# Latent-attention stage: ACT and DVE take each slot's results in the slot in which PE makes them

## The chip, the cores and the metric

One core of a Trainium2 chip runs the whole program. The metric is the device time of one execution in microseconds (us). Engines: PE (TensorE, matrix products; its weight loads are listed as PEld), ACT (ScalarE), DVE (VectorE), POOL (GpSimd) and SP (SyncE, which here only issues DMAs). Each engine works through its own list of instructions in order; semaphores tie the lists together.

## The reference, cut to what matters

The input x is 16 batches of 256 tokens of 128 numbers. Three blocks follow each other, each on a layer-normed x:

```
x = x + 0.5 * ffn(layernorm(x))     # latent attention (16 heads of 8), then 4 experts, one per token
x = x + attn(layernorm(x))          # 8 heads of 64 with one shared key and value head
x = x + 0.5 * ffn(layernorm(x))     # the same ffn again

# the latent attention inside ffn, per batch (t = 256 tokens):
q = rope(rmsnorm(x) @ Wq.T)                    # 16 heads of 8
latent = layernorm(rmsnorm(x) @ Wdkv.T)        # 64 numbers a token
k, v = rope(latent @ Wuk.T), latent @ Wuv.T
out = softmax(causal(q k / sqrt(8))) v  @ Wo.T
```

## The kernel before, in words

The program runs five phases in turn: latent attention (`mla_phase`), experts (`moe_phase`), the 8-head attention (`mqa_phase`), then latent attention and experts again. Only `mla_phase` is touched by the change, and it runs twice.

`mla_phase` is a pipeline written out by hand: no planner orders it. A loop over i runs from -5 to 17, and each pass has six **slots** p = 0 to 5. In pass i the scores and exponentials are those of batch i, while smaller work of batches i-2 to i+5 stands in the same slots: normalisation, projections, and the output of earlier batches. `ok(b)` leaves out batches that don't exist, so that passes -5 to -1 are a run-up and passes 12 to 17 a run-down; in passes 0 to 11 every slot is full.

In one slot PE does, in this order: transposed scores of batch i (`transposed_scores`, L687, into two banks `st`), plain scores of batch i+1 or i+2 (`plain_scores`, L704 and the causal mask L709, into three banks `mxp`, used only for the row maxima), then one or two **turns**, then in slots 0, 1, 4 and 5 the products with the values (`value_products`, L726, into one bank `ov`).

A turn is one small product of the chain. All turns share two accumulator banks, A and B, so a turn may start only when the result that lay in its bank before has been taken (`TURN_BEFORE`, a wait on `S.taken`). `TURNS` gives for each slot the bank, the kind and the offset of the batch: slot 0 makes v (A) and out_t (B); slot 1 latent_t (B) and wo (A); slot 2 max_t (A) and k (B); slot 3 head_t0 (B) and un_t (A); slot 4 latent (B) and q (A); slot 5 head_t1 (B). ACT takes v, out_t, latent_t, max_t's high part, un_t and latent. DVE takes wo (`add_out`, L581), q and k (`rotary_products`, L553), the heads (`norm_heads`, L560 and L563) and max_t's low part (`lower_maxima`, L586).

ACT in slot p: the first exponential (`exponential`, L446), then `others(i, p)`, then the second exponential. `others` mostly takes what PE made in the slot before: out_t and v, made in slot 0, are copied in slot 1; un_t, made in slot 3, in slot 4; products with the values also one slot later. PE's transposed scores of the next slot wait for both exponentials of this one.

DVE in slot p: in slots 0, 2, 3 and 5 first a result that PE made in the slot before (second heads, wo, k, q), then the two row maxima of this slot (`maximum`, L573), then the rest: `norm_latents` in slot 0, `norm_rows` (which makes un) in slot 2, `lower_maxima` in slot 3, the first heads and `row_stats` in slot 4, `latent_stats` in slot 5.

POOL turns, splits and masks: `rotate` adds the two halves of q or k, `lower` makes the low part, `causal` (L410) masks two units of exponentials a slot. SP sends for each batch five DMAs of q, two of the maxima and four of k into `stack`, from which the scores read.

Of the kernel before, what the change touches and what calls it, by code (L numbers as in the profile page):

```python
# [17 lines left out]
KT = SEQ // P  # L18
# [18 lines left out]
def due(count):  # L37

    return max(count, 0) if is_int(count) else count
# [208 lines left out]
def mla_phase(nc, T, S, base, L=None, A=None):  # L248
# [3 lines left out]
    with tiles:  # L252
# [42 lines left out]
        def n(b):  # L295
            return b + (base + 1)
# [5 lines left out]
        def group(b, o):  # L302

            return (b + base) * GRP + (o + 1)
# [59 lines left out]
        def _(pool):  # L364
# [50 lines left out]
            for i in range(FIRST_I, LAST_I + 1):  # L415
                for p in range(PAIRS_T):
                    if p == 0 and ok(i + 3):
                        latent_factors(i + 3)
                    if p == 0 and ok(i + 4):
                        row_factors(i + 4)  # L420
                    if p == 1 and ok(i + 3):
                        lower(i + 3, "q")
                    if p == 3 and ok(i + 3):
                        rotate(i + 3, "k")
                    if p == 4 and ok(i + 3):
                        lower(i + 3, "k")
                    if p == 5 and ok(i + 4):
                        rotate(i + 4, "q")
                    if ok(i):
                        causal(i, 2 * p)  # L430
                        causal(i, 2 * p + 1)
                    if p in (1, 3) and ok(i + 4):
                        norm_rows(i + 4, (1, 3).index(p))

        @block.scalar
        def _(act):
            def copy_out(kind, b, dst, src, func=ACT.Copy, **kw):
                act.wait_ge(S.turn[kind], n(b))
                act.activation(dst, src, func, **kw).then_inc(S.taken[kind], 1)

            def exponential(b, u):
                p, j = divmod(u, 2)
                act.wait_ge(S.st_full[j], (b + base) * PAIRS_T + (p + 1))
                last = b - (1 if u < RING else 0)
                act.wait_ge(S.ov_full, due(group(last, 2 * (p // 3) + j)))
                act.activation(pr[:, u % RING, :], st[u % NST][:, :], ACT.Exp, scale=MSCALE).then_inc(S.exp, 1)  # L446

            def upper(b, kind):
                act.wait_ge(S.rot[kind], n(b))
                if n(b) > 1:  # L450
                    act.wait_ge(S.sent[kind][(b - 1) % 2], sent(b - 1, Q_DMAS if kind == "q" else K_DMAS))
                act.activation(parts[kind][:, 0, :], rot[kind][:, :], ACT.Copy).then_inc(S.hi[kind], 1)

            def take_products(b, o):
                act.wait_ge(S.ov_full, group(b, o))
                act.wait_ge(S.turn["head_t1"], due(n(b - 2)))
                g = 2 * (o % 2) + o // 2
                act.activation(ot[:, b % 2, g, :], ov[:, 0:SEQ], ACT.Copy).then_inc(S.ov_taken, 1)  # L458

            def others(i, p):  # L460
                if p == 0:
                    if ok(i + 3):
                        upper(i + 3, "q")
                    if ok(i - 1):
                        take_products(i - 1, 1)
                if p == 1:
                    if ok(i):
                        act.wait_ge(S.ov_full, due(group(i - 2, GRP - 1)))
                        copy_out("v", i, va[i % 2][:, :, :, 0:MD],
                                 misc["v"][:, 0:SEQ].rearrange("p (k h d) -> p k h d", k=KT, h=MH))  # L470
                    if ok(i - 2):
                        act.wait_ge(S.turn["wo"], due(n(i - 3)))
                        copy_out("out_t", i - 2, onT[:, :], misc["out_t"][:, 0:SEQ])
                    if ok(i - 1):
                        take_products(i - 1, 2)
                if p == 2:
                    if ok(i + 3):
                        act.wait_ge(S.turn["k"], due(n(i + 3 - LATS)))
                        act.wait_ge(S.turn["v"], due(n(i + 3 - LATS)))
                        copy_out("latent_t", i + 3, latT[(i + 3) % LATS][:, :], misc["latent_t"][0:LAT, 0:SEQ],  # L480
                                 ACT.Identity, scale=T.ln_g[:, 0:1], bias=T.ln_b[:, 0:1])
                    if ok(i - 1):
                        take_products(i - 1, 3)
                if p == 3 and ok(i + 1):
                    act.wait_ge(S.turn["max_t"], n(i + 1))
                    act.wait_ge(S.maxrow, due(n(i) * MAX_DMAS))
                    act.activation(mt_hi[:, :], misc["max_t"][0:MH, 0:SEQ], ACT.Copy).then_inc(S.mt_hi, 1)
                if p == 4:
                    if ok(i + 4):
                        act.wait_ge(S.turn["q"], due(n(i + 3)))  # L490
                        copy_out("un_t", i + 4, unT[:, :], misc["un_t"][:, 0:SEQ], scale=T.norm1[:, 0:1])
                    if ok(i + 3):
                        upper(i + 3, "k")
                if p == 5:
                    if ok(i + 4):
                        act.wait_ge(S.latn, due(n(i + 3)))
                        copy_out("latent", i + 4, lat[:, :, :].rearrange("p k c -> p (k c)"),
                                 misc["latent"][:, 0:KT * LAT])
                    if ok(i):
                        take_products(i, 0)  # L500

            for i in range(FIRST_I, LAST_I + 1):
                for p in range(PAIRS_T):
                    if L and i in (1, 3) and p < SLICES:
                        upper_slice(act, T, L, i // 2, p)
                    if ok(i):
                        exponential(i, 2 * p)
                    others(i, p)
                    if ok(i):
                        exponential(i, 2 * p + 1)  # L510

        @block.vector
        def _(dve):
# [42 lines left out]
            def norm_heads(b, k):  # L556
                kind = f"head_t{k}"
                heads = misc[kind][:, :].rearrange("p (h c) -> p h c", c=MW)
                dve.wait_ge(S.turn[kind], n(b))
                dve.reciprocal(rec[:, k, :], heads[:, :, MD]).then_inc(S.recip[k], 1)  # L560
                dve.wait_ge(S.recip[k], n(b))
                dve.wait_ge(S.turn["out_t"], due(n(b - 1)))
                dve.tensor_tensor(on[:, k, :, :], heads[:, :, 0:MD],  # L563
                                  rec[:, k, :].unsqueeze(2).to_broadcast([P, MH, MD]), ALU.mult)\
                    .then_inc(S.taken[kind], 1)
# [17 lines left out]
            def lower_maxima(b):  # L583
# [2 lines left out]
                dve.tensor_tensor(mt_lo[:, :], misc["max_t"][0:MH, 0:SEQ], mt_hi[:, :].bitcast(F32),  # L586
                                  ALU.subtract).then_inc(S.taken["max_t"], 1)

            for i in range(FIRST_I, LAST_I + 1):
                for p in range(PAIRS_T):  # L590
                    if L and i in (1, 3) and p >= PAIRS_T - SLICES:
                        lower_slice(dve, T, L, i // 2, p - (PAIRS_T - SLICES))
                    if p == 0 and ok(i - 2):
                        norm_heads(i - 2, 1)
                    if p == 2 and ok(i - 2):
                        add_out(i - 2)
                    if p == 3 and ok(i + 3):
                        rotary_products("k", i + 3)
                    if p == 5 and ok(i + 4):
                        rotary_products("q", i + 4)  # L600
                    off, pp = plain_at(p)
                    if ok(i + off):
                        maximum(i + off, 2 * pp)
                        maximum(i + off, 2 * pp + 1)
                    if p == 0 and ok(i + 3):
                        norm_latents(i + 3)
                    if p == 2 and ok(i + 4):
                        norm_rows(i + 4)
                    if p == 3 and ok(i + 1):
                        lower_maxima(i + 1)  # L610
                    if p == 4 and ok(i - 1):
                        norm_heads(i - 1, 0)
                    if p == 4 and ok(i + 5):
                        if L and i + 5 == X_FIRST:
                            dve.wait_ge(L.x, 16)
                        row_stats(i + 5)
                    if p == 5 and ok(i + 4):
                        latent_stats(i + 4)
# [1058 lines left out]
```

## Time and profile before

| | |
|---|---|
| median of 3 runs | 1599.58 us (1599.28 to 1602.37) |
| the profiled execution | 1593.37 us, its span 1591.6 us |
| busy over the span | PE 1349.2 us (85%), DVE 1116.4 (70%), POOL 864.8 (54%), ACT 825.9 (52%) |
| mean granted clock of PE | 0.927 of full speed |
| first latent stage | from about 11 to 387 us; its batch 0 begins at 61.8, batch 12 at 320.2 |
| second latent stage | from about 974 to 1354 us; its batch 0 begins at 1025.3, batch 12 at 1290.9 |

All times in the rows are us from the start of the span unless marked ns. The granted clock is the share of full speed that the chip gives PE: 1.00 is 2.4 GHz, 0.5 is 1.2 GHz, and a value between is a mean over a stretch in which both occurred. A busy share is a mean over stages with different limits; what a change in one stage is worth has to be read in that stage.

### The profile page before, as it was taken

The page shows a single profiled execution, that of the slowest core. Times are in us where ns is not written, and L with a number is a line of the kernel's source. Part 1 is how long each engine was busy: PE and PEld are TensorE (multiplying, and loading weights), DVE is VectorE, ACT ScalarE, POOL GpSimd, SP SyncE. Part 2 cuts the span into 40 slices and gives each one's busy share as a digit, 9 for nine tenths or more (in the row PEclk, how much of TensorE's full clock was granted, in tenths as well). Part 3 has the DMA queues.
Part 4 walks back from the last instruction along what each step waited for, and adds up shares of the span by engine and source line. Part 5 has one row for each costly group of instructions (what it writes and reads, how often), then busy time and mean ns, then how long its engine had stood idle before and what let it go on. Part 6 is the DMA issues. An engine that isn't in the chain of part 4 may idle for free. (4 is left out here: it accounts for less than half of the span.)

```text
span 1591.6 us, 30425 instructions
## 1 busy us (share of the span) xinstructions
PE 1349.2 (85%) x9792; PEld 978.1 (61%) x9792; DVE 1116.4 (70%) x2688; ACT 825.9 (52%) x1993; POOL 864.8 (54%) x1215
## 2 busy tenths in 40 slices
PE   3888888896999997888989884888888888799998
PEld 2555555564777776766777663555555555577776
DVE  4667555562788886899999984655555563588886
ACT  1355444453555555777777772243444455355555
POOL 5566555542777674344344344555555543476775
PEclk9899988897999999999999997687898898899999
DMA  5222221210000000000000001221212120000000
GB/s 160 72 76 53 56 53 51 54 30 2 1 1 1 1 0 1 2 1 1 0 0 0 0 2 28 70 58 44 56 45 57 48 53 3 1 8 14 7 13 14
DMA packets 46136, 45.10 MB, mean 28 GB/s; under 512 B 4608, under 2 KB 44736, under 8 KB 45760
## 3 DMA queue, kind: packets, MB, share of 16 engines
q1 hardware_dynamic: 46016, 43.58, 10.1%
q8 instruction: 65, 1.06, 0.3%
q14 instruction: 55, 0.45, 0.1%
HBM read 5.82 MB, written 2.10 MB: 5 GB/s over the span
## 5 line engine op out<-in xcount | busy, mean ns | idle before, releaser
L446 ACT ACTIVATE mla_pr<-mla_st 128x512 f32<-128x512 f32 x384 | 228.9, 598 | 337.0 <-PE mla_st L687 337.0
L573 DVE TENSOR_REDUCE mla_mx<-mla_mxp 128x2 f32<-128x512 f32 (+1 forms) x384 | 246.9, 684 | 185.2 <-PE mla_mxp L709 184.6
L893 POOL TENSOR_TENSOR moe_h_lo<-moe_h,moe_h_hi 128x512 fp32r<-128x512 f32 x192 | 257.7, 1355 | 99.2 <-ACT moe_h_hi L917 97.7
L410 POOL TENSOR_SCALAR_AFFINE_SELECT mla_pr<-mla_pr 128x256 f32<-128x256 f32 (+1 forms) x384 | 182.6, 485 | 144.8 <-ACT mla_pr L446 142.2
L917 ACT ACTIVATE moe_h_hi<-moe_h 128x512 fp32r<-128x512 f32 x256 | 161.7, 631 | 184.3 <-DVE moe_h L1007 181.7
L1007 DVE TENSOR_SCALAR moe_h<-moe_hp,weights 128x512 f32<-128x512 f32 x192 | 142.0, 746 | 54.9 <-PE moe_hp L1044 53.9
L726 PE MATMUL mla_ov<-mla_pr,va 128*32 128x256 f32 (+1 forms) x2048 | 127.2, 373 | 2.7 <-ACT mla_ot L458 2.2
L687 PE MATMUL mla_st<-stack 64*128 64x256 f32 (+1 forms) x1024 | 121.0, 331 | 9.6 <-ACT mla_pr L446 8.9
L1308 ACT ACTIVATE mqa_pr<-mqa_s,mqa_nmax 128x256 f32<-128x256 f32 x256 | 118.4, 472 | 14.3 <-DVE mqa_nmax L1389 13.2
L1398 DVE TENSOR_SCALAR mqa_pr<-mqa_pr,mqa_recs 128x256 f32<-128x256 f32 x256 | 111.0, 475 | 4.5
L687 PEld LDWEIGHTS mla_st<-stack 64*128 64x128 f32 x1024 | 84.0, 205 | 47.0 <-issue 30.8
L1482 PE MATMUL mqa_ptp<-ident,mqa_pr 128*128 128x128 f32 x512 | 81.2, 281 | 37.1 <-DVE mqa_pt L1240 32.5
L704 PE MATMUL mla_mxp<-stack 64*128 64x256 f32 (+1 forms) x1024 | 108.9, 299 | 3.6 <-DVE mla_mx L573 3.6
L1040 PE MATMUL moe_hp<-moe_x_hi,w_lo 128*128 128x512 f32 x256 | 108.1, 422 | 0.0
L1059 PE MATMUL moe_yp<-moe_h_lo,w_hi 128*128 128x512 f32 x256 | 103.3, 403 | 2.1 <-POOL moe_h_lo L893 1.7
L1041 PE MATMUL moe_hp<-moe_x_hi,w_hi 128*128 128x512 f32 x256 | 102.7, 401 | 0.0
L1044 PE MATMUL moe_hp<-moe_x_lo,w_hi 128*128 128x512 f32 x256 | 102.0, 398 | 0.0
L1056 PE MATMUL moe_yp<-moe_h_hi,w_lo 128*128 128x512 f32 x256 | 101.5, 396 | 0.0
L1057 PE MATMUL moe_yp<-moe_h_hi,w_hi 128*128 128x512 f32 x256 | 100.8, 394 | 0.0
L1482 PEld LDWEIGHTS mqa_ptp<-ident,mqa_pr 128*128 128x128 f32 x512 | 56.2, 141 | 70.7 <-DVE mqa_pr L1398 45.8
L726 PEld LDWEIGHTS mla_ov<-mla_pr,va 128*32 128x32 f32 x2048 | 58.4, 120 | 65.9 <-issue 38.0
L1281 POOL TENSOR_TENSOR mqa_qst<-mqa_q_all,mqa_qst 64x512 fp32r<-64x512 f32 x64 | 81.3, 1271 | 29.0 <-ACT mqa_q_all L1320 28.9
(151 smaller groups left out, 3134.9 us busy)
## 6 DMA issues: line engine op xcount, KB each, us to landing
stack<-mla_parts_q SPq DMA_DIRECT2D x128, 128.0 KB
stack<-mla_parts_k SPq DMA_DIRECT2D x128, 128.0 KB, 2.4
U<-in_w SPq DMA_DIRECT2D x2, 1024.0 KB, 8.1
out<-X SPq DMA_DIRECT2D x8, 256.0 KB, 2.3
stack<-stack SPq DMA_DIRECT2D x32, 32.0 KB
weights<-in_weights SPq DMA_DIRECT2D x1, 877.5 KB, 8.5
X<-in_x SPq DMA_DIRECT2D x1, 512.0 KB, 4.2
stack<-mla_mt_hi SPq DMA_DIRECT2D x32, 16.0 KB
```

Of the source, the lines that this page charges most:

```text
L410: pool.affine_select(out=view, in_=view, compare_op=ALU.is_ge, fill=0.0, base=0, pattern=[[0, view.shape[1]], [1, P]], channel_multiplier=-1)\
L446: act.activation(pr[:, u % RING, :], st[u % NST][:, :], ACT.Exp, scale=MSCALE).then_inc(S.exp, 1)
L573: dve.tensor_reduce(mx[:, b % 2, t, HH * j + h:HH * j + h + nh], mxp[u % NMX][:, :].rearrange("p (h k) -> p h k", h=nh), AX.X, ALU.max, ne ...
L687: ins = pe.matmul(st[(2 * p + j) % NST][:, m * size:(m + 1) * size], keys(b % BUFS, j, h, t0, P), queries(b % BUFS, j, h, t0, size), start ...
L704: pe.matmul(banks[j][:, m * size:(m + 1) * size], queries(b % BUFS, j, h + m, t * P, P), keys(b % BUFS, j, h + m, 0, size), start=(m == 0) ...
L726: ins = pe.matmul(ov[MW * m:MW * (m + 1), kt * P:SEQ], va[b % 2][:, kt, h, :], pr[:, u % RING, at:at + size], start=(kt == 0), stop=(kt == ...
L893: pool.tensor_tensor(h_lo[r][:, :], h[r][:, :], h_hi[r][:, :].bitcast(F32), ALU.subtract)\
L917: act.activation(h_hi[r][:, :], h[r][:, :], ACT.Copy).then_inc(S.h_hi[r], 1)
L1007: dve.tensor_scalar(h[r][:, :], hp[r][:, :], T.b1[:, q:q + 1], 0.0, ALU.add, ALU.max)\
L1308: ins = act.activation(pr[:, h % PR4, t, :], sp_[s][:, t * SEQ:(t + 1) * SEQ], ACT.Exp, bias=nmax[:, h, t:t + 1], accum_out=sums[:, h, t:t ...
L1398: ins = dve.tensor_scalar(pr[:, h % PR4, t, :], pr[:, h % PR4, t, :], recs[:, h, t:t + 1], None, ALU.mult)
L1482: ins = pe.transpose(ptp[:, at:at + P], pr[:, h % PR4, t, kt * P:(kt + 1) * P], T.ident[:, :])
```

## The change

ACT now does both exponentials of a slot first, then takes that same slot's turn results in the order of `TURNS`, then that slot's product with the values. The conversion of q to its high part moves from slot 0 to the end of slot 5 of the pass before, that of k from slot 4 to the end of slot 3. DVE does the two maxima of a slot first and then takes that same slot's turn results; `norm_rows` moves from slot 2 to slot 1, and q is taken before `row_stats` rather than after it. POOL makes the low part of q in slot 0 rather than slot 1. PE's list and SP's list are untouched.

```diff
@@ POOL
-                    if p == 1 and ok(i + 3):
+                    if p == 0 and ok(i + 3):
                         lower(i + 3, "q")
@@ ACT
-            def others(i, p):
...
+            def take_turn(kind, b):
+                src = misc[kind]
+                if kind == "v":
+                    act.wait_ge(S.ov_full, due(group(b - 2, GRP - 1)))
+                    copy_out("v", b, va[b % 2][:, :, :, 0:MD],
+                             src[:, 0:SEQ].rearrange("p (k h d) -> p k h d", k=KT, h=MH))
+                if kind == "out_t":
+                    act.wait_ge(S.turn["wo"], due(n(b - 1)))
+                    copy_out("out_t", b, onT[:, :], src[:, 0:SEQ])
...
             for i in range(FIRST_I, LAST_I + 1):
                 for p in range(PAIRS_T):
                     if ok(i):
                         exponential(i, 2 * p)
-                    others(i, p)
-                    if ok(i):
                         exponential(i, 2 * p + 1)
+                    for _, kind, off in TURNS[p]:
+                        if ok(i + off):
+                            take_turn(kind, i + off)
+                    if p in VALUE_SLOTS:
+                        off, o = VALUE_SLOTS[p]
+                        if ok(i + off):
+                            take_products(i + off, o)
+                    if p == 5 and ok(i + 4):
+                        upper(i + 4, "q")
+                    if p == 3 and ok(i + 3):
+                        upper(i + 3, "k")
@@ DVE
+            def take_turn(kind, b):
+                if kind == "wo":
+                    add_out(b)
+                if kind in ("q", "k"):
+                    rotary_products(kind, b)
+                if kind == "max_t":
+                    lower_maxima(b)
+                if kind in ("head_t0", "head_t1"):
+                    norm_heads(b, int(kind[-1]))
...
-                    if p == 0 and ok(i - 2):
-                        norm_heads(i - 2, 1)
-                    if p == 2 and ok(i - 2):
-                        add_out(i - 2)
-                    if p == 3 and ok(i + 3):
-                        rotary_products("k", i + 3)
-                    if p == 5 and ok(i + 4):
-                        rotary_products("q", i + 4)
                     off, pp = plain_at(p)
                     if ok(i + off):
                         maximum(i + off, 2 * pp)
                         maximum(i + off, 2 * pp + 1)
+                    for _, kind, off in TURNS[p]:
+                        if ok(i + off):
+                            take_turn(kind, i + off)
                     if p == 0 and ok(i + 3):
                         norm_latents(i + 3)
-                    if p == 2 and ok(i + 4):
+                    if p == 1 and ok(i + 4):
                         norm_rows(i + 4)
-                    if p == 3 and ok(i + 1):
-                        lower_maxima(i + 1)
-                    if p == 4 and ok(i - 1):
-                        norm_heads(i - 1, 0)
```

## Rows read from the trace of the kernel before

**Rows 1.** Stretches: length, busy per engine, granted clock, DMA share, GB/s.

```profile
61.80:320.19 258.39, 216.29 (x2064) 141.25 (x2064) 158.11 (x387) 122.46 (x291) 149.82 (x277) 0.90 0.22 57
320.19:387.00 66.81, 54.62 (x616) 35.44 (x612) 28.76 (x61) 36.36 (x83) 25.94 (x53) 0.94 0.07 19
1025.30:1290.90 265.60, 224.80 (x2064) 146.28 (x2064) 155.05 (x380) 118.34 (x283) 148.52 (x278) 0.87 0.20 52
1290.90:1354.00 63.10, 54.41 (x602) 34.91 (x599) 27.06 (x56) 35.75 (x82) 25.81 (x52) 0.89 0.07 20
```

**Rows 2.** Waits of PE, 61.8 to 320.19: total, times, longest.

```profile
PE mla_miscB L635 <- DVE mla_on L563: 19.4, 11, 1.8
PE mla_miscA L631 <- DVE mla_mt_lo L586: 11.0, 12, 1.5
PE mla_miscB L645 <- ACT mla_onT L439: 6.7, 10, 0.7
...
PE mla_miscB L645 <- DVE mla_latn L546: 0.2, 1, 0.2
```

**Rows 3.** Waits of PE, 1025.3 to 1290.9: the third and the last.

```profile
PE mla_miscB L645 <- ACT mla_onT L439: 6.8, 10, 0.7
...
PE mla_miscB L635 <- ACT mla_unT L439: 0.2, 1, 0.2
```

**Rows 4.** Waits of PE in the run-downs, first row of each stage.

```profile
PE mla_st L687 <- ACT mla_pr L446: 4.6, 6, 1.4
...
PE mla_st L687 <- ACT mla_pr L446: 4.0, 5, 1.5
```

**Rows 5.** Stretches of one batch by slot, and batch 12 (last); columns as Rows 1.

```profile
275.24:278.02 2.78, 2.78 (x36) 1.78 (x32) 2.49 (x9) 1.66 (x4) 2.14 (x6) 1.00 0.03 8
278.02:281.33 3.31, 2.63 (x36) 1.73 (x32) 1.72 (x3) 1.92 (x5) 2.88 (x7) 1.00 0.21 52
281.33:283.87 2.54, 2.52 (x27) 1.89 (x24) 1.07 (x2) 1.79 (x4) 1.06 (x2) 1.00 0.47 130
283.87:287.40 3.53, 2.64 (x24) 1.67 (x22) 3.10 (x7) 1.33 (x3) 2.50 (x5) 1.00 0.03 9
287.40:290.20 2.80, 1.06 (x11) 0.64 (x10) 1.78 (x5) 1.75 (x4) 1.29 (x3) 1.00 0.02 6
290.20:294.13 3.93, 3.91 (x24) 2.43 (x24) 1.30 (x5) 0.00 (x0) 0.84 (x3) 0.57 0.51 133
294.13:297.00 2.87, 2.63 (x38) 1.69 (x34) 1.63 (x5) 1.53 (x4) 1.61 (x3) 1.00 0.05 11
319.65:334.78 15.13, 14.27 (x170) 9.75 (x166) 11.44 (x25) 9.44 (x22) 8.39 (x18) 1.00 0.23 59
```

**Rows 6.** Timeline of slots 3 and 4: start, length, instruction, idle before and releaser.

```profile
262.15 0.68 DVE L553 TENSOR_TENSOR mla_turned_k<-mla_miscB,latent_weights 128x512 f32<-128x512 f32 x1
...
262.75 1.27 DVE L573 TENSOR_REDUCE mla_mx<-mla_mxp 128x4 f32<-128x512 f32 x2
...
263.94 0.40 DVE L586 TENSOR_TENSOR mla_mt_lo<-mla_miscA,mla_mt_hi 16x256 fp32r<-16x256 f32 x1
...
264.40 0.44 PE L631 MATMUL mla_miscA<-ident,mla_un 128*128 128x128 f32 x2 [0.86 <-DVE mla_mt_lo L586]
...
266.65 0.72 POOL L400 TENSOR_TENSOR mla_parts_k<-mla_rot_k,mla_parts_k 128x256 fp32r<-128x256 f32 x1 [1.51 <-ACT mla_parts_k L452]
...
267.45 0.47 DVE L517 BATCH_NORM_STATS2 mla_st<-X 128x6 f32<-128x128 f32 x2
...
267.59 1.12 PE L635 MATMUL mla_miscB<-latent_weights,mla_unT 128*128 128x64 f32 x4 [1.76 <-DVE mla_on L563]
267.96 0.25 DVE L521 BATCH_NORM_AGGREGATE mla_mv<-mla_st 128x2 f32<-128x6 f32 x2
...
268.50 2.02 PE L640 MATMUL mla_miscA<-mla_unT,latent_weights 128*128 128x256 f32 x4
```

**Rows 7.** Waits of ACT, 144.12 to 320.19: total, times, longest.

```profile
ACT mla_pr L446 <- PE mla_st L687: 96.3, 48, 6.0
```

More of the change, by code:

```diff
@@ L458, in take_products @@
                 act.activation(ot[:, b % 2, g, :], ov[:, 0:SEQ], ACT.Copy).then_inc(S.ov_taken, 1)
-            def others(i, p):
[L461 to L466, printed above, removed]
-                    if ok(i):
[L468 to L483, printed above, removed]
-                if p == 3 and ok(i + 1):
[L485 to L500, printed above, removed]
@@ new lines, in take_turn @@
+            def take_turn(kind, b):
[7 more added lines that the diff above has]
+                    copy_out("out_t", b, onT[:, :], src[:, 0:SEQ])
+                if kind == "latent_t":
+                    act.wait_ge(S.turn["k"], due(n(b - LATS)))
+                    act.wait_ge(S.turn["v"], due(n(b - LATS)))
+                    copy_out("latent_t", b, latT[b % LATS][:, :], src[0:LAT, 0:SEQ],
+                             ACT.Identity, scale=T.ln_g[:, 0:1], bias=T.ln_b[:, 0:1])
+                if kind == "max_t":
+                    act.wait_ge(S.turn["max_t"], n(b))
+                    act.wait_ge(S.maxrow, due(n(b - 1) * MAX_DMAS))
+                    act.activation(mt_hi[:, :], src[0:MH, 0:SEQ], ACT.Copy).then_inc(S.mt_hi, 1)
+                if kind == "un_t":
+                    act.wait_ge(S.turn["q"], due(n(b - 1)))
+                    copy_out("un_t", b, unT[:, :], src[:, 0:SEQ], scale=T.norm1[:, 0:1])
+                if kind == "latent":
+                    act.wait_ge(S.latn, due(n(b - 1)))
+                    copy_out("latent", b, lat[:, :, :].rearrange("p k c -> p (k c)"), src[:, 0:KT * LAT])
@@ L507, in _ @@
                         exponential(i, 2 * p)
-                    others(i, p)
-                    if ok(i):
                         exponential(i, 2 * p + 1)
+                    for _, kind, off in TURNS[p]:
[9 more added lines that the diff above has]
+                        upper(i + 3, "k")
         @block.vector
@@ L587, in lower_maxima @@
                                   ALU.subtract).then_inc(S.taken["max_t"], 1)
+            def take_turn(kind, b):
[3 more added lines that the diff above has]
+                    rotary_products(kind, b)
+                if kind == "max_t":
+                    lower_maxima(b)
+                if kind in ("head_t0", "head_t1"):
+                    norm_heads(b, int(kind[-1]))
             for i in range(FIRST_I, LAST_I + 1):
@@ L604, in _ @@
                         maximum(i + off, 2 * pp + 1)
+                    for _, kind, off in TURNS[p]:
+                        if ok(i + off):
+                            take_turn(kind, i + off)
                     if p == 0 and ok(i + 3):
                         norm_latents(i + 3)
-                    if p == 2 and ok(i + 4):
+                    if p == 1 and ok(i + 4):
                         norm_rows(i + 4)
-                    if p == 3 and ok(i + 1):
-                        lower_maxima(i + 1)
-                    if p == 4 and ok(i - 1):
-                        norm_heads(i - 1, 0)
                     if p == 4 and ok(i + 5):
```

## The prediction

> **What bounds the kernel now.** I read the table of stretches first, then the waits of PE inside the latent stages, then one batch slot by slot, then the timeline around the longest wait. The change touches only the two latent stages. In passes 0 to 11, where all slots are full, they take 258.39 and 265.60 us [rows 1], 21.5 and 22.1 us a batch. PE is busy 216.29 and 224.80 of these; DVE, the next, 158.11 and 155.05 [rows 1]. So PE is the bound, but it loses time twice over. First, it waits for results to be taken out of its turn banks: for the heads on DVE 19.4 us in 11 waits of up to 1.8, for the low part of the maxima on DVE 11.0 in 12, for out_t on ACT 6.7 in 10 [rows 2]. These three make up 37.1 of 41.4 us, the sum of that view's nine rows; the second stage has 40.2 us in eight rows, of which the third and the last are shown [rows 3]; its first two have the same times as the first stage's. Second, its granted clock is only 0.90 and 0.87 on average [rows 1].
>
> The slots of one batch show where. In six of the seven stretches the clock is 1.00; in the stretch right after slot 4's wait, 290.20 to 294.13, it is 0.57 [rows 5], mostly the lower level of 1.2 GHz. The timeline has the cause of the wait: un_t (L631) starts 0.86 us late because `lower_maxima` on DVE stood behind two maxima, and latent (L635) starts 1.76 us late because the heads, made a slot earlier, stood behind the two maxima of slot 4 [rows 6]. Then the four products of q (L640) take 2.02 us. So a result is made in slot p and taken in slot p+1, behind work that PE itself must first produce in p+1: each of these waits is of the order's own making.
>
> **The change part by part.**
>
> *The three waits.* The two maxima take 1.27 us, the low part 0.40, k 0.68 [rows 6]. In the new order slot 2 of DVE is 1.27 + 0.40 + 0.68 = 2.35 us, beside a PE slot of 2.54 [rows 5]; the low part is then ready nearly a slot before un_t asks for it in slot 3, and its 0.86 goes. The heads of slot 3 come right after slot 3's maxima, while PE makes un_t and slot 4's scores: the 1.76 goes. out_t is copied at the end of slot 0 rather than between the exponentials of slot 1: its 0.68 (3.31 less 2.63 busy, [rows 5]) goes. So does 0.24 before the second heads (2.87 less 2.63, [rows 5]), since ACT copies latent in slot 4.
>
> *The clock.* In batch 12, where un_t, latent and q no longer exist and the 1.76 us wait with them, the clock is 1.00 over all 15.13 us although PE is still idle for 0.86 us in all [rows 5]. I take it that without the long wait the drop doesn't come. At full clock the stretch of 3.93 us is 3.93 x 0.57 = 2.24: 1.69 less.
>
> The Trainium skill (TensorE: Matmul & The Clock Gate, "A second HAM failure mode: psum-queue depth-cycling") speaks against this: short idles between groups of matmuls, if frequent, are enough there to make the clock swing between its two levels. By it the 1.69 us would stay, and the sum would be that of rival 1. Batch 12's clock of 1.00 speaks for the drop to go.
>
> *Sum for a full batch.* The seven stretches add up to 21.76. Less 0.68, 0.86, 1.76, 0.24 and 1.69: 16.53. A second way: batch 12 is 15.13 with a wait of about 0.7 for out_t [rows 2]; 14.4 without it, plus un_t 0.44 and the half of the slowed 1.12 and 2.02 [rows 6], 1.57: 16.4. A third, from the stage: 258.39 less 41.4 of waits and less a tenth for the clock (25.8) is 191, 265.60 less 40.2 and 34.5 is 191: 15.9 a batch, if nothing new is idle. I take 16.5, so 12 x 16.5 = 198 a stage: 60.4 saved in the first, 67.6 in the second, **128.0** together; with 15.9 it would be 142.
>
> *What covers the rest.* ACT waits inside a slot for PE's last product, and behind that stand the next slot's exponentials. These need scores that PE makes only after that product, and ACT idles 96.3 of 176 us for those scores today [rows 7], so the order costs it nothing; if that cover went, a slot's copies (some 0.4 us each by the gap in batch 12) would go before the next exponential. The second exponential no longer waits behind up to three copies. On DVE all turns stand behind 1.27 us of maxima; PE meets that in slot 3, where the first heads need k's bank, with 2.54 - 2.35 = 0.2 us to spare. If k is late by half a pair of maxima (0.64) in each of 24 batches it costs 15; if never, 0. I put 0.2 a batch, **+5**, nearer to the cover that the sum shows. `norm_rows` in slot 1 has all it needs from a pass before: 0. POOL's low part of q (0.72, [rows 6]) now goes before two masks of slot 0, whose exponentials PE uses first in slot 4: 0, and at most 0.72 x 24 = 17 if POOL ran a whole slot late, which its 149.82 busy of 258.39 [rows 1] speaks against.
>
> *DMAs.* The high parts of q and k move ahead on ACT, by the slot's first exponential or more, so q's five DMAs, the two of the maxima and k's four start no later within the pass; SP's order is the same, and the scores need them a pass later: 0.
>
> *Run-up and run-down.* In the empty passes -5 to -2 the statistics of the latent follow `row_stats`, which now stands behind q and no longer fills DVE's idle time: 0.47 + 0.25 = 0.72 [rows 6] in at most four passes of two stages, +6 at most; against it un_t's wait goes there too, some -4. I take 0. In the run-downs PE waits 11.3 us (seven rows) and 8.0 (four rows), most of it for the second exponential [rows 4], and the clock of 0.94 and 0.89 [rows 1] loses another 4.0 and 6.9. ACT's work there stays, so I take half of the 30.2: **-15**; ends 0 and -30.
>
> *Total.* The profiled execution took 1593.37 us; 1593.4 - 128.0 - 15 + 5 = 1455. The median of the runs shown, 1599.58, is 6.2 above that execution, so the forecast for the median is **1462**, range of this case 1438 to 1490.
>
> **The rivals.**
>
> *1. The waits go, the low clock stays.* For it: small idle stretches remain, and batch 12, the only full one without the drop, has no q and no latent. Against it: its clock of 1.00, and the 1.00 of six stretches of seven [rows 5]. Saved are the waits alone, 41.4 + 40.2 and half of 19.3 in the run-downs, 91: 1509.
>
> *2. One wait survives.* DVE's slot 2 is nearly as long as PE's, so the heads' or the maxima's wait may come back as about 0.9 a batch, with the drop in every second batch (0.85 a batch): 24 x 1.75 = 42 above the forecast, 1504. For it: 0.2 us of room; against it: in slot 3 DVE has 1.27 us of maxima and the heads only, and catches up.
>
> *3. Slower: DVE becomes the bound of the turns.* Each of four DVE turns in a batch (k, both heads, wo) now stands behind two maxima of its own slot. If DVE falls behind PE by one pair, each is late by 1.27: 5.1 us a batch, in place of the 3.5 that goes, and the low clock remains: 24 x 1.6 = 38 more, 1638. It decides from the point where DVE's work in a slot exceeds PE's, on average: DVE has 158.11 us to do in a stage that I forecast at 198 [rows 1], so 80%; only a run of slots without recovery would do it.
>
> *4. The change doesn't do what it says*, because ACT's own in-order waits (for POOL's rotated k in slot 3, for the value products) put its copies where they were. Then no change, 1600. Against it: POOL today waits for k from DVE and for ACT's high part (1.51 us, [rows 6]) rather than they for it.
>
> **How the numbers follow.** Chances: forecast 0.74, rival 1 0.12, rival 2 0.07, rival 3 0.04, rival 4 0.03. A measurement of this kernel tells 0.2%, about 3 us, from no change. Forecast and rivals 1 and 2 are all faster: 0.93; same 0.03; slower 0.04. The range reaches from 1438 (15.9 a batch is 1448, with more of the run-downs) to 1512, just past rivals 1 and 2; outside are the slower and the unchanged case and the tails.
>
> **What would show it.** Right: in passes 0 to 11 a period of 16 to 17 us; no wait of PE above 0.3 us for the heads, the low part of the maxima or out_t; L640's four products in 1.0 to 1.3 us; a clock above 0.97 in both latent stages; the other stages as before to within 2 us. Wrong: a clock below 0.93 with the waits gone (rival 1), waits for k or the heads on DVE (2 and 3), exponentials that start later after their scores than before (4). The prediction falls if the period stays above 18.5.

## The result, and the profile after

The changed kernel takes 1433.36 us (median of four executions; 1427.15 to 1438.71) against 1599.43 us for the kernel before, also over four: a ratio of 0.8962, 95% interval 0.891 to 0.9014. The forecast was 1462 with a range of 1438 to 1512: the sign and the mechanism held, the gain was larger than forecast, and the time lies 5 us below the range. The profiled execution took 1438.31 us, its span 1436.6.

The stretches of the two latent stages, full batches and run-down of each; columns as in [rows 1], which they answer:

```profile
64.67:250.94 186.27, 185.10 (x2065) 130.65 (x2066) 156.82 (x386) 129.52 (x293) 147.47 (x276) 1.00 0.30 79
250.94:313.10 62.16, 55.01 (x614) 36.39 (x612) 28.18 (x63) 38.37 (x82) 25.58 (x53) 0.92 0.08 20
956.10:1141.60 185.50, 184.85 (x2065) 130.55 (x2066) 152.07 (x378) 126.37 (x285) 145.60 (x276) 1.00 0.29 74
1141.60:1204.50 62.90, 55.73 (x614) 36.92 (x612) 28.20 (x63) 38.37 (x82) 25.58 (x53) 0.89 0.07 20
```

In the full batches PE is now busy 185.10 of 186.27 us and its granted clock is 1.00, where it was 0.90 and 0.87 [rows 1]. The twelve batches take 186.27 and 185.50 us instead of 258.39 and 265.60: 152.2 us less, nearly all of the 155.1 by which the profiled executions differ. The run-downs can't be compared line by line: [rows 1] end the second stage at 1354.0 us, but PE's last product of that stage ended at 1358.8, 4.8 us later. From the start of batch 12 to PE's last product the two run-downs took 66.3 and 67.9 us before and take 61.4 and 62.1 now. All that is left of PE's waits, 64.67 to 250.94, where [rows 2] had 41.4 us in nine rows:

```profile
PE mla_miscB L630 <- DVE mla_on L556: 0.5, 2, 0.3
PE mla_miscB L640 <- DVE mla_latn L539: 0.4, 1, 0.4
PE mla_mxp L699 <- DVE mla_mx L566: 0.2, 1, 0.2
```

One batch by slot, from slot 1 round to slot 0, columns as in [rows 5]:

```profile
174.51:176.95 2.44, 2.44 (x36) 1.80 (x32) 1.47 (x4) 1.91 (x4) 2.44 (x5) 1.00 0.02 3
176.95:179.07 2.12, 2.12 (x26) 1.56 (x23) 1.46 (x5) 1.68 (x4) 2.12 (x6) 1.00 0.56 144
179.07:181.63 2.56, 2.56 (x25) 2.04 (x24) 2.32 (x6) 1.24 (x3) 1.52 (x4) 1.00 0.16 46
181.63:184.99 3.36, 3.35 (x35) 2.18 (x34) 2.92 (x7) 1.94 (x5) 2.74 (x6) 1.00 0.28 69
184.99:187.42 2.43, 2.43 (x39) 1.75 (x36) 1.88 (x8) 1.47 (x3) 1.80 (x3) 1.00 0.34 89
187.42:190.21 2.79, 2.79 (x38) 1.79 (x34) 2.72 (x11) 2.41 (x6) 1.53 (x6) 1.00 0.34 93
```

They sum to 15.70 us, and in every batch of both stages past the first four the distance from one first exponential to the next (the **period**) is 15.70. Before, slot 4 alone (the fifth and sixth stretch of [rows 5]) took 6.73 us; now it takes 3.36.

### The profile page after: what moved, and what is told of

Read it like the earlier page. It is cut to its first block and busy times, and to the rows that moved or that the text cites. A ratio compares the mean times of both kernels' runs of the same rounds, so it can differ in the third digit from the quotient of the medians.

```text
span 1436.6 us, 30425 instructions
## 1 busy us (share of the span) xinstructions
PE 1287.2 (90%) x9792; PEld 959.7 (67%) x9792; DVE 1109.9 (77%) x2688; ACT 846.2 (59%) x1993; POOL 859.6 (60%) x1215
## 5 line engine op out<-in xcount | busy, mean ns | idle before, releaser
L446 ACT ACTIVATE mla_pr<-mla_st 128x512 f32<-128x512 f32 x384 | 207.7, 594 | 42.8 <-PE mla_st L682 42.0
L410 POOL TENSOR_SCALAR_AFFINE_SELECT mla_pr<-mla_pr 128x256 f32<-128x256 f32 (+1 forms) x384 | 177.1, 484 | 65.3 <-ACT mla_pr L446 63.2
L699 PE MATMUL mla_mxp<-stack 64*128 64x256 f32 (+1 forms) x1024 | 114.4, 299 | 5.0 <-DVE mla_mx L566 4.9
L721 PE MATMUL mla_ov<-mla_pr,va 128*32 128x256 f32 (+1 forms) x2048 | 113.5, 341 | 0.2
L458 ACT ACTIVATE mla_ot<-mla_ov 128x256 f32<-128x256 f32 x128 | 49.2, 384 | 89.1 <-PE mla_ov L721 88.7
```

The source lines that it names most:

```text
L410: pool.affine_select(out=view, in_=view, compare_op=ALU.is_ge, fill=0.0, base=0, pattern=[[0, view.shape[1]], [1, P]], channel_multiplier=-1)\
```

## The experiments

e1 and e2 were executed four times each, e7 six times, the others once; what those show is read inside their one execution.

**Which engine's part does it.** Two kernels, each with one part of the change in the code of before.

```diff
# e1: ACT's block from the changed kernel, DVE and POOL from the kernel before
# e2: DVE's block from the changed kernel, ACT and POOL from the kernel before
```

> ACT's part of the change alone (both exponentials first, then its own slot's results); DVE and POOL as before. Main theory: each wait of PE belongs to the engine that takes the result, and the long ones belong to DVE. So out_t's wait (0.7 us a batch) and the second heads' (0.2) go, the waits for the first heads (1.8) and for the low part of the maxima (0.9) stay, and the clock still drops after the first: granted clock 0.87 to 0.91 in the full batches, period about 20.8 us instead of 22, total about 1560 us. Rival: ACT's order carries the gain, because the second exponential no longer stands behind copies: period below 18.5, total below 1515.

> DVE's part alone (both maxima first, then its own slot's results; row norms a slot earlier); ACT and POOL as before. Main theory: the first heads' wait goes and with it most of the drop of the clock (0.96 or more in the full batches); out_t's 0.7 stays; a new wait appears, since DVE now asks in slot 2 for the high part of the maxima that ACT still makes in slot 3, so k is taken about 1 us late and the first heads' turn waits for it. Period about 18.3 us, total about 1510. Rival, the drop has another cause than the long wait: clock stays near 0.9 and the period near 20, total 1550.

ACT's part alone took 1539.18 us (ratio 0.9638, 0.9572 to 0.9704) with a period of 20.3 us. DVE's alone took 1521.0 (0.9505, 0.9445 to 0.9565) with 18.9. I had expected about 1560 and 1510. The stretch of the first stage's full batches with ACT's part (columns as in [rows 1]), and the largest waits of PE in it:

```profile
64.80:309.00 244.20, 208.87 (x2053) 140.91 (x2062) 155.80 (x386) 130.61 (x294) 149.05 (x277) 0.90 0.23 61
```

```profile
PE mla_miscB L628 <- DVE mla_on L556: 19.3, 11, 1.8
PE mla_miscA L624 <- DVE mla_mt_lo L579: 12.2, 12, 1.5
```

The same stretch with DVE's part, and its waits of PE that matter:

```profile
64.60:287.00 222.40, 190.74 (x2052) 128.94 (x2064) 159.10 (x388) 122.48 (x292) 149.67 (x276) 1.00 0.25 67
```

```profile
PE mla_miscB L661 <- DVE mla_turned_k L553: 11.6, 11, 1.1
PE mla_miscB L647 <- ACT mla_onT L439: 6.8, 10, 0.7
PE mla_miscB L637 <- ACT mla_unT L439: 6.1, 11, 0.6
PE mla_miscB L661 <- ACT mla_lat L439: 2.7, 11, 0.2
```

The waits stay with the engine that was left as it was. ACT's part leaves the two DVE waits of [rows 2] and the clock at 0.90. DVE's part takes these two away and the clock is 1.00 in the full batches; it leaves out_t's 0.7, and makes the forecast 1.1 us for k, since the high part of the maxima comes a slot too late for DVE (it waits up to 1.4 us for it). The 0.6 for un_t I had not expected. The two gains, 61 and 80 us, come to 141, while the whole change gave 166: the parts need each other, for DVE's early taking makes new waits, of 1.1 and 0.6 us, as long as ACT takes its results late. POOL's part of the change is in neither; no wait of PE in either is for POOL, but no run has that part alone. ACT's part gives something else by itself: its run-downs take 57.3 us each, with the clock at 1.00, against 66.3 and 67.9.

So the rival that ACT's order carries the gain falls. The one that the drop has another cause than the long wait loses most of its ground: DVE's part removes the 1.8 and the 0.9 us wait together, and still has four waits of 0.2 to 1.1 us in a batch, 2.5 us in all, without a drop. The next run has the longer of the two by itself.

**The long wait by itself.** One step of DVE is undone in the changed kernel:

```diff
-                if kind in ("head_t0", "head_t1"):
-                    norm_heads(b, int(kind[-1]))
+                if kind == "head_t1":
+                    norm_heads(b, 1)
...
                         maximum(i + off, 2 * pp + 1)
+                    if p == 4 and ok(i - 1):
+                        norm_heads(i - 1, 0)
```

> The changed kernel with one step undone: DVE takes the first heads behind the two maxima of slot 4 again. Main theory: PE waits about 1.8 us before latent in each batch, its weight load about 2.0, and the clock falls in the stretch after it, by itself, with all other waits gone: 15.7 + 2.0 + 1.7 = 19.4 us a batch, granted clock about 0.91, total about 1520. Rival: the drop needs the other waits too; then 17.7 us a batch, clock 0.98 or more, total about 1480.

It took 1495.26 us. Both theories were partly right, for the periods are of several kinds within one execution: 17.45 in most batches of the second stage and in three of the first, 20.5 in the last four of the first stage, 19.0 in two of the second, the rest (stage starts apart) between. The wait is there in 22 of the 24 full batches, and the clock falls in 10 of them; before the change, with the wait of 0.9 ahead of it, it fell in 19 of 22. Two stretches of it, two batches at 17.45 and four of about 20.5, and the work after the wait in one batch of each:

```profile
151.30:186.20 34.90, 31.06 (x352) 22.23 (x354) 25.61 (x65) 21.52 (x50) 24.33 (x46) 1.00 0.25 65
206.40:288.40 82.00, 74.32 (x704) 51.55 (x706) 52.69 (x124) 43.46 (x96) 49.15 (x93) 0.83 0.21 56
```

```profile
180.75 0.66 PE L632 MATMUL mla_miscB<-latent_weights,mla_unT 128*128 128x64 f32 x4 [1.76 <-DVE mla_on L556]
181.24 1.08 PE L637 MATMUL mla_miscA<-mla_unT,latent_weights 128*128 128x256 f32 x4
182.25 0.86 PE L723 MATMUL mla_ov<-mla_pr,va 128*32 128x256 f32 x16
...
259.68 0.66 PE L632 MATMUL mla_miscB<-latent_weights,mla_unT 128*128 128x64 f32 x4 [1.76 <-DVE mla_on L556]
260.18 1.11 PE L637 MATMUL mla_miscA<-mla_unT,latent_weights 128*128 128x256 f32 x4
261.21 1.51 PE L723 MATMUL mla_ov<-mla_pr,va 128*32 128x256 f32 x16
```

The wait is 1.76 us both times. After the first the clock stays at 1.00; after the second the value products take 1.51 us instead of 0.86, and the work runs slow, at 0.50, until about 268. So the wait alone can bring the drop, and doesn't always: it costs 1.75 us (17.45 less 15.70) for certain, and up to 3.05 more (20.5 less 17.45) where the clock falls.

**Size and place of the wait.** DVE is held up by work that the computation doesn't need:

```diff
# e5, ahead of the first heads (slot 3)          # e6, ahead of k (slot 2)
+ if kind == "head_t0":                          + if kind == "k" and b >= LATS:
+     dve.memset(idle[:, :], 0.0)  # 128x1024    +     dve.tensor_reduce(idle[:, 0:1], X[:, 0:1700], AX.X, ALU.max)
```

> The changed kernel, with DVE held up for about 0.9 us (a fill of a spare tile) before it takes the first heads in slot 3: work that the computation doesn't need. It sets a wait of PE of about 0.9 us where 1.8 stood before the change. Theory: the wait is paid once (15.7 + 0.9 = 16.6 us a batch) and no drop of the clock follows in any batch (1.00 in the full batches), total about 1456. Rival: any wait at this place, before latent and q, brings the drop, as often as 1.8 did: some batches of 18 us or more, clock under 0.95.

> The changed kernel, with DVE held up for about 1.8 us (a maximum over an unneeded tile) before it takes k in slot 2, from batch 3 on: the long wait of PE at another place, ahead of the turn of the first heads in slot 3, with none before latent if DVE catches up. Theory: the length of the wait decides and not its place, so the period is about 17.3 us in batches without a drop and some batches show a stretch at 0.5 to 0.6 of the clock and 18.5 to 20.5 us; total 1475 to 1510. Rival: the drop belongs to the turns of latent and q; then clock 1.00 in all full batches, period 17.3 throughout, total about 1470.

e5 took 1451.92 us, e6 1479.57. The stretches of the full batches of e5 (both stages), and its largest wait of PE in the first:

```profile
63.90:261.40 197.50, 185.15 (x2065) 130.66 (x2066) 166.02 (x397) 130.51 (x294) 148.65 (x276) 1.00 0.28 75
960.20:1156.90 196.70, 184.80 (x2065) 130.52 (x2066) 161.00 (x389) 127.53 (x285) 146.02 (x276) 1.00 0.27 70
```

```profile
PE mla_miscB L633 <- DVE mla_on L557: 11.8, 11, 1.3
```

A wait of 1.03 us in most batches (11.8 us over 11 waits, the longest 1.3) makes the period 16.72, 1.02 more, with the clock at 1.00 in all 24 batches. In e6 PE waits 1.47 us ahead of the heads (in one batch 1.6), the period is 17.20, and two batches of 24 take 18.7; a third drop is in the second batch of the first stage, the one with the wait of 1.6. One batch of e6 without a drop, one with it and that early one, and the largest wait of PE in the full batches:

```profile
236.60:253.80 17.20, 15.73 (x177) 11.06 (x177) 14.55 (x34) 10.64 (x26) 12.13 (x23) 1.00 0.26 66
253.80:272.50 18.70, 17.23 (x177) 12.22 (x177) 13.88 (x30) 10.74 (x26) 12.14 (x23) 0.91 0.24 62
80.49:98.33 17.84, 16.29 (x169) 11.07 (x169) 15.99 (x34) 11.31 (x27) 12.97 (x23) 0.90 0.24 63
```

```profile
PE mla_miscB L657 <- DVE mla_turned_k L547: 16.3, 11, 1.6
```

So the drop isn't a property of latent's and q's turns: a long wait at another place can be followed by it too, though seldom: 3 of 22 batches with the wait. Whether it is rarer there because the wait is shorter or because of its place, these runs don't show. A wait of 1.0 to 1.3 us ahead of latent brought it nowhere.

**What a short wait costs.** One step of ACT undone, out_t copied in slot 1 between the exponentials; then, in the same way, latent_t in slot 2; and k taken by DVE at the start of slot 3.

```diff
# e4 (e9: the same for latent_t at p == 2)          # e8
      exponential(i, 2 * p)                         + if p == 3 and ok(i + 3):
+ if p == 1 and ok(i - 2):                          +     rotary_products("k", i + 3)
+     take_turn("late_out_t", i - 2)                  off, pp = plain_at(p)
+ if ok(i):
      exponential(i, 2 * p + 1)
```

> The changed kernel with one other step undone: ACT copies out_t between the exponentials of slot 1 again. It tests how a wait is priced. Theory: the price is the idle time of the weight loads (0.96 us before the change), which also wait, and not that of the matmuls (0.68): 15.7 + 0.96 = 16.66 us a batch, clock 1.00 in the full batches, total about 1456. Rival A: the matmul rows price it: 16.38, total 1450. Rival B: any wait of this size brings the clock down again: above 17.5, clock below 0.95.

> The changed kernel with k taken by DVE at the start of slot 3 instead of the end of slot 2, as before the change. Before, this cost no idle time in PE's matmul rows, but 0.5 us a batch in the rows of its weight loads, ahead of the first heads' turn. Theory, that idle weight loads are a price of their own which the forecast left out: the period rises from 15.70 to between 15.9 and 16.2 us with the clock at 1.00, total about 1440. Rival, only idle matmuls cost: 15.70, total unchanged at 1427 to 1438.

> The changed kernel with latent_t copied by ACT between the exponentials of slot 2 instead of at the end of slot 1, as before the change; there it left only the weight loads of k idle, 0.28 us a batch, and the matmuls hardly at all. Theory of the weight loads: period 15.8 to 16.0 us, clock 1.00, total about 1437. Rival: 15.70 and no change.

e4 took 1449.52 us with a period of 16.29, 0.59 more; clock 1.00. Its wait in a batch, and the wait rows of its matmuls and of its weight loads in the first stage's full batches:

```profile
177.50 0.39 PE L707 MATMUL mla_mxp<-neg,ident_bf 128*128 128x256 bf16 x2
178.29 0.41 PE L643 MATMUL mla_miscB<-ident,mla_latn 128*64 128x128 f32 x2 [0.40 <-ACT mla_onT L439]
```

```profile
PE mla_miscB L643 <- ACT mla_onT L439: 4.4, 10, 0.8
...
PEld mla_miscB L643 <- ACT mla_onT L439: 7.2, 10, 1.1
```

The matmuls show 0.40 idle, the weight loads about 0.7, and the price is 0.59, between the two; period and total lie nearest to rival A. e9 took 1429.35 with a period of 15.77: its weight loads wait 0.31 a batch, its matmuls practically not at all, and the price is 0.07 (k's products start 0.40 after max_t instead of 0.31):

```profile
PEld mla_miscB L647 <- ACT mla_latT L439: 3.4, 11, 0.5
```

So my theory that idle weight loads are the price fails: 0.31 of it cost 0.07. e8 told nothing about it: the period was 15.70 and the wait that it was to bring back did not come (two times in eleven batches), since k is early enough there. What fits both is plainer, and stands in the start times. Rows of matmuls overlap. In the changed kernel the pair that e4 holds apart reads

```profile
175.18 0.39 PE L704 MATMUL mla_mxp<-neg,ident_bf 128*128 128x256 bf16 x2
175.41 0.38 PE L640 MATMUL mla_miscB<-ident,mla_latn 128*64 128x128 f32 x2
```

0.23 us from start to start, against 0.79 in e4: 0.56 of the 0.59. The idle time before the second row, 0.40, leaves out the 0.16 by which it overlapped the first. The same holds for the heads and un_t in slot 3. In the changed kernel the first heads (L654) start 0.44 us after the mask products before them, which themselves take 0.60, and un_t (L626) 0.43 after the heads.

```profile
180.44 0.60 PE L704 MATMUL mla_mxp<-neg,ident_bf 128*128 128x512 bf16 x2
180.88 0.60 PE L654 MATMUL mla_miscB<-ident,mla_ot 128*128 128x128 f32 x4
181.31 0.38 PE L626 MATMUL mla_miscA<-ident,mla_un 128*128 128x128 f32 x2
```

Before the change the same three (slot 3 of the batch of [rows 5]) read

```profile
284.88 0.61 PE L709 MATMUL mla_mxp<-neg,ident_bf 128*128 128x512 bf16 x2
285.51 0.66 PE L659 MATMUL mla_miscB<-ident,mla_ot 128*128 128x128 f32 x4
287.03 0.44 PE L631 MATMUL mla_miscA<-ident,mla_un 128*128 128x128 f32 x2 [0.86 <-DVE mla_mt_lo L586]
```

that is, 0.63 and 1.52 from start to start. The wait view has no matmul wait for the heads, since they start as the mask products end; yet they came 0.19 later than they can. Un_t came 1.09 later, for an idle time of 0.86.

**What the executions differ in, and a version with a shorter run-up.** e7 puts the row statistics ahead of q again on DVE in slot 4 (`row_stats(i + 5)` moved before the loop over `TURNS[p]`); the changed kernel was run again beside it.

> The changed kernel once more, unaltered, as the measure for the next run and to see what the two times of it, 1427 and 1438 us, differ in. If the difference lies in the latent stages, a batch there shows a drop of the clock that another profile doesn't have; if it lies in the 8-head attention, that phase takes about 357 us in a fast execution and about 362 in a slow one, and the latent stages are alike to within 1 us.

> The changed kernel with the row statistics ahead of q again on DVE in slot 4. Theory: in the empty passes -5 to -2 they fill DVE's wait for q again, 0.72 us a pass off the chain that leads to the next latent; batch 0 begins at about 62 us instead of 64.7 in the first stage and up to 2 us sooner in the second, the full batches stay at 15.70 us; total 3 to 5 us below the changed kernel, about 1429. Rival: q 0.7 us later makes its high part late on ACT at the end of slot 5, and the period grows: above 15.9, total 1438 or more.

> The changed kernel once more, for a profile. Its executions take either about 1427 or about 1438 us. Theory: the difference is the clock in the run-downs (batches 14, 15 and the rest of the stage), 31 us at a clock of 1.00 and 36 at 0.8, twice; an execution near 1427 shows both run-downs at 0.97 or more and one near 1438 both at about 0.8. Rival: it lies in the 8-head attention (357 or 362 us).

The changed kernel took 1434.65 us again (ratio 0.8941, 0.89 to 0.8983), with executions from 1426.9 to 1438.8. e7 took 1424.29 (0.8889, 0.8852 to 0.8926), from 1421.3 to 1428.8. The two intervals overlap, so the times alone don't part them; the run-ups do. Against the changed kernel's second profile, batch 0 of e7 begins at 62.7 us instead of 64.8, the second run-up takes 50.0 instead of 51.2, and the first batch 0.6 less in both stages: 4.6 us, within the 3 to 5 expected, with the period unchanged at 15.70. Part of that is the clock, 0.90 against 0.87 in the first run-up; against the third profile (below), where it is 0.90 as well, batch 0 comes 1.3 us and the second run-up 0.8 us sooner, 3.3 us with the first batches. Where the rest of its median's lead of 10 us comes from shows in the profiles. The two run-downs of e7's profile, and those of the changed kernel's second profile (1438.76 us):

```profile
248.40:306.50 58.10, 50.51 (x612) 33.85 (x612) 28.21 (x65) 38.15 (x82) 25.71 (x53) 0.99 0.08 22
1131.30:1194.30 63.00, 56.31 (x614) 36.98 (x612) 28.23 (x65) 38.41 (x82) 25.71 (x53) 0.88 0.07 20
```

```profile
251.10:314.10 63.00, 56.31 (x612) 36.83 (x612) 28.16 (x65) 38.35 (x82) 25.57 (x53) 0.89 0.07 20
1142.00:1205.00 63.00, 56.34 (x614) 36.92 (x612) 28.20 (x63) 38.35 (x82) 25.58 (x53) 0.89 0.07 20
```

A run-down takes 58.1 us where the clock stays up and 63.0 where it falls, with the same work. A third profile of the changed kernel, of an execution of 1428.69 us, had 60.6 us at 0.94 and 58.1 at 1.00. Against the 1438.76 of the second that is 7.3 of 10.1 us; the 8-head attention (360.1 against 361.5) and the run-ups (1.3 together) make up the rest. So my theory held for the larger part, though not with both run-downs at full clock. That e7 makes the run-downs keep the clock is not shown: one of its two fell.

## Where the prediction was right, and the step that failed

*The three waits go:* right; 41.4 us became 1.1 in the first stage, and e1 and e2 show that each belonged to the engine that took the result late.

*The clock:* right in the change itself, 1.00 against 0.90 and 0.87 in the full batches, and rival 1 fell. What e3, e5 and e6 add is that a long wait makes the drop possible, not certain. I had it as a fixed 1.69 us of a batch. The trace of before could have told me: I called batch 12 the only full one without the drop, but batches 2, 3 and 4 of the first stage have the wait of 1.76 us and the clock at 1.00 too. Batch 4:

```profile
144.12:164.29 20.17, 16.59 (x180) 10.95 (x176) 12.93 (x33) 9.97 (x25) 12.36 (x23) 1.00 0.22 57
```

*The sum for a full batch failed.* I took 16.53 from the slots, rounded it to 16.5, and so had 198 us a stage; 15.70 was measured, below the 16 to 17 that I had named as the sign of being right, and 186.3 and 185.5 a stage: 24 us too much in both stages together. Of these 24 x 0.80 = 19 are the slots' own; the other 5 are the first batches of a stage, 13.6 to 14.9 us, which I had counted as full. The step that failed is the price of a removed wait: I took the idle time before the row that waited. Batch 4 above shows it without the clock: less its four waits of 0.67, 0.86, 1.76 and 0.24 us it would be 16.64, and 0.94 of that went as well. By the distances from start to start, slot 1 is short by 0.19 beyond its wait (the pair of e4), slots 2 and 3 by 0.53 (0.19 at the heads and 0.23 at un_t, the rest in k and around), and slot 5 by 0.2 (the second heads start 0.64 after their mask products in batch 4 and 0.23 now, for a wait of 0.24). That is the overlap of matmuls which the waits had prevented. Slot 4, with the longest wait, is not short. Its rows after the change

```profile
182.30 0.39 PE L704 MATMUL mla_mxp<-neg,ident_bf 128*128 128x256 bf16 x2
182.70 0.66 PE L630 MATMUL mla_miscB<-latent_weights,mla_unT 128*128 128x64 f32 x4
```

still don't overlap: they are 0.40 apart from start to start, and the weight loads of latent still wait for the first heads on DVE (3.7 us in 11 waits of the first stage). In e6, where that wait comes in only one of its steady batches, they are 0.23 apart. So 0.17 us a batch is left there. My 0.08 too little in slot 4 is the clock's term, 1.69 where batch 4 gives 1.61. My third way, 15.9 from the whole stage, was the nearest, and I passed it over.

*New waits on DVE, +5:* none came that PE's matmul rows show. DVE took k 0.25 us before the heads asked for its bank (180.63 against 180.88), about the room that I had worked out, and that was enough. Rivals 2 and 3 fell.

*Run-down and run-up:* -10.7 us for -15. Where the clock stays up both run-downs together come to -19.6 (57.3 us each in e1, and in the second of the third profile); in the profiled execution it fell in both and took 9 of that back. The waits for the second exponential, which I called most of the run-downs' waits, were 8.6 of 19.3 us. In the run-ups it was +3.1 for 0, 2.8 of it in the first, where the clock was also lower, 0.87 for 0.93; e7, with the row statistics back in their place, gained 3.3 to 4.6 including the first batches.

*The other phases:* 4.8 us longer in the profiled execution, 4.6 of it in the 8-head attention, in which nothing was changed; I had allowed 2.

From the 1455 forecast for the profiled execution these make 1455 - 24 - 5 + 4 + 3 + 5 = 1438, its time. *The step from the profile to the median failed too:* I added 6.2 us because the kernel before had run that much slower than its profile in the median; the changed kernel ran 4.9 faster than its own. Those 11 us are differences between executions, and between the two executions of the changed kernel compared above most of it was whether the clock fell in a run-down. I had no row for carrying the 6.2 over. Either of the two failed steps alone would have left the time inside the range.

## What to carry to other kernels

When engines hand results around through shared buffers, let each take a result in the slot in which it is made, in the order of the maker, and do first the work that the maker waits for. Take over such a reordering for all the engines at once: the halves gave 61 and 80 us, the whole 166. Price a removed wait by the distance from start to start in a stretch without it, not by the idle time between rows; not all of the saving stands in the wait view. And look in the trace of before for a stretch that has the wait and lacks its supposed effect: here three batches showed that the clock needn't fall.

## What the runs showed of the hardware that was not expected

The same wait of 1.76 us of PE was followed by full clock in some batches and by the lower level in others of the same execution of e3, there for nearly 7 us in its last four first-stage batches; it cost 1.75 us a batch without the drop and up to 4.8 with it. In e5 waits of 1.0 to 1.3 us were followed by no drop in 22 batches, in e6 waits of 1.5 to 1.6 us by a drop in 3 of 22, and in e2 four waits of together 2.5 us a batch, none above 1.1, by none in the steady batches. In which batch the clock falls stays open. In the run-downs, which do the same work, it made 7.3 of the 10.1 us between two executions of one kernel.
